# Target attention on eight cores: the first transfer split in two, the first keys issued later, ten warm-up matmuls

### What is the reference?

```python
att_in = concatenate([qe, keys, qe - keys, qe * keys], axis=-1)   # 1024 x 200 x 512
h = relu(att_in @ W1 + b1)                                       # 256 wide
h = relu(h @ W2 + b2)                                            # 128 wide
scores = (h @ W3 + b3)[..., 0]
scores = where(mask > 0, scores, -10000.0)
probs = softmax(scores) * (mask > 0)
probs = probs / max(probs.sum(-1), 1e-12)
user_interest = einsum('bn,bnd->bd', probs, keys)
```

### What was edited?

`first` is loaded in two transfers: all but the query block (448 KB), then the query block (128 KB). The bias product takes the difference block first, then waits for the query block; its two halves go to two PSUM banks. The first keys are issued on ScalarE's queue behind its first exponential, with its table load, instead of ahead of it. There are ten warm-up matmuls instead of eight. b3 is used on VectorE at step 8 instead of step 2.

```diff
-WARM_HEAD = 8
+WARM_HEAD = 10
...
-            sp.dma_start(first_sb[:], first).then_inc(first_loaded, 16)
+            sp.dma_start(first_sb[:, H1:], first[:, H1:]).then_inc(weights1_loaded, 16)
+            sp.dma_start(first_sb[:, 0:H1], first[:, 0:H1]).then_inc(query_weights_loaded, 16)
             sp.dma_start(second_sb[:], second).then_inc(second_loaded, 16)
...
+            act.wait_ge(window_cleared, 1)
+            nc.scalar.activation(first_exp[:], w3_window[:, MOST_ROWS:MOST_ROWS + 1], ACT.Exp)
             act.dma_start(keys[:, 0:CHUNKS[0]].rearrange("p a b -> p (a b)"), keys_t[:, 0:CHUNKS[0] * W]
                           ).then_inc(keys_loaded[0], 16)
-
-            act.wait_ge(window_cleared, 1)
-            nc.scalar.activation(first_exp[:], w3_window[:, MOST_ROWS:MOST_ROWS + 1], ACT.Exp)
...
-                nc.scalar.activation(biases[:, h], layer2_ps[:, 0, h * n_users:(h + 1) * n_users],
+                nc.scalar.activation(biases[:, h], layer2_ps[:, h, 0:n_users],
...
-            dve.wait_ge(first_loaded, 16)
+            dve.wait_ge(weights1_loaded, 16)
             nc.vector.tensor_tensor(key_weights[:], w1_k, w1_diff, ALU.subtract).then_inc(key_weights_ready, 1)
...
-                if t == 2:
+                if t == GROUPS[0]:
                     find_masked_score()
-                if t == GROUPS[0]:
                     make_first_rows()
...
-                pe.wait_ge(first_loaded, 16)
-                for h in range(HALVES):
-                    for w in (w1_q, w1_diff):
-                        last = nc.tensor.matmul(layer2_ps[:, 0, h * n_users:(h + 1) * n_users],
-                                                w[:, h * P:(h + 1) * P], queries, start=w is w1_q, stop=w is w1_diff)
+                pe.wait_ge(weights1_loaded, 16)
+                for w in (w1_diff, w1_q):
+                    if w is w1_q:
+                        pe.wait_ge(query_weights_loaded, 16)
+                    for h in range(HALVES):
+                        last = nc.tensor.matmul(layer2_ps[:, h, 0:n_users], w[:, h * P:(h + 1) * P], queries,
+                                                start=w is w1_diff, stop=w is w1_q)
```

More of the change, by code:

```diff
@@ L207, in target_attention_kernel @@
         score_ps = psum("score_ps", [P, SCORE_BUFS, 512])
-        first_loaded = sem("first_loaded")
+        weights1_loaded = sem("weights1_loaded")
+        query_weights_loaded = sem("query_weights_loaded")
         second_loaded = sem("second_loaded")
```

### What did one profiled run look like?

How to read it: one execution, slowest core, us unless ns; L and a number is a source line. 1 busy time by engine, 2 the same in 40 slices (tenths; PEclk the granted TensorE clock), 3 DMA queues, 4 the chain that set the end, 5 groups by cost and what they waited for, 6 DMA issues and landing times.

```text
span 193.7 us, 3687 instructions; the slowest of 8 cores (189.1 to 193.7 us)
## 1 busy us (share of the span) xinstructions
PE 183.5 (95%) x1077; PEld 168.5 (87%) x1077; DVE 175.3 (90%) x536; ACT 170.7 (88%) x433; POOL 7.8 (4%) x12
## 2 busy tenths in 40 slices
PE   7399999999999999999999999999999999999970
PEld 7398999979998899979997999979998999798430
DVE  0358999998999999999999999999999999988695
ACT  3049999968999799999999999999999999999585
POOL 2000000000000000000000000000000000000173
PEclk9999999999999999999999999999999999999997
DMA  6779999999083007600460029200750084004900
GB/s 136 171 221 303 343 344 333 323 338 325 40 197 149 0 3 107 242 0 1 76 268 3 2 17 237 98 0 3 135 208 5 3 179 165 0 0 31 323 2 3
DMA packets 7891, 25.84 MB, mean 133 GB/s; under 512 B 1480, under 2 KB 2240, under 8 KB 7872
## 3 DMA queue, kind: packets, MB, share of 16 engines
q1 hardware_dynamic: 7728, 25.41, 44.1%
q10 hardware_dynamic: 144, 0.20, 0.6%
HBM read 25.46 MB, written 0.16 MB: 132 GB/s over the span
## 4 chain that ended last, share of the span: by engine, by line
PE 88%; DMA 4%; POOL 3%; ACT 1%; DVE 1%; issue 1%; POOLq 0%; ACTq 0%; DVEq 0%
PE layer_ps L721 46%; PE layer_ps L743 35%; PE score_ps L759 6%; DMA first_sb<-first 4%; POOL spread L406 3%; PE layer_ps L707 1%; ACT hidden L444 1%; DVE spread L625 1%; POOLq L150 0%; ACT spread L467 0%; DVE kept L599 0%; ACT exps L477 0%; DVE pooled L640 0%; DVE kept L613 0%; ACTq L150 0%
## 5 line engine op out<-in xcount | busy, mean ns | idle before, releaser
L444 ACT ACTIVATE hidden<-layer_ps,biases 128x200 f32<-128x200 f32 x256 | 94.7, 526 | 8.1 <-PE layer_ps L721 7.8
L721 PE MATMUL layer_ps<-keys,user_weights 128*128 128x200 f32 x512 | 99.6, 339 | 0.2 <-ACT hidden L444 0.2
L721 PEld LDWEIGHTS layer_ps<-keys,user_weights 128*128 128x128 f32 x512 | 90.1, 193 | 5.1 <-issue 4.4
L558 DVE TENSOR_TENSOR hidden_low<-hidden,hidden_high 128x800 fp32r<-128x800 f32 x62 | 61.3, 988 | 1.9 <-ACT hidden_high L453 1.6
L453 ACT CAST hidden_high<-hidden 128x800 fp32r<-128x800 f32 x61 | 59.8, 980 | 0.6
L541 DVE SCALAR_TENSOR_TENSOR user_weights<-first_sb,key_weights 128x256 f32<-128x256 f32 x128 | 56.0, 480 | 0.0
L743 PE MATMUL layer_ps<-hidden_high,w_high 128*128 128x400 f32 x124 | 51.5, 415 | 0.0
L743 PE MATMUL layer_ps<-hidden_low,w_high 128*128 128x400 f32 x124 | 42.8, 345 | 0.0
L743 PE MATMUL layer_ps<-hidden_high,w_low 128*128 128x400 f32 x124 | 42.7, 344 | 0.0
L459 ACT ACTIVATE hidden<-layer_ps,second_sb 128x400 f32<-128x400 f32 x48 | 35.6, 742 | 1.5 <-PE layer_ps L743 1.5
L625 DVE SCALAR_TENSOR_TENSOR spread<-keys,spread 128x200 f32<-128x200 f32 x98 | 31.7, 363 | 0.0
(11 more groups left out here) (45 smaller groups left out, 69.4 us busy)
## 6 DMA issues: line engine op xcount, KB each, us to landing
keys<-keys_t SPq DMA_DIRECT2D x15, 800.0 KB, 20.8
spread<-kept_dram SPq DMA_DIRECT2D x28, 402.0 KB, 6.0
keys<-keys_t SPq DMA_DIRECT2D x3, 200.0 KB, 8.9
first_sb<-first SPq DMA_DIRECT2D x1, 576.0 KB, 7.2
mask_int<-mask SPq DMA_DIRECT2D x28, 3.1 KB
kept_dram<-kept SPq DMA_DIRECT2D x28, 3.1 KB
keys<-keys_t ACTq DMA_DIRECT2D x1, 200.0 KB, 7.3
second_sb<-second SPq DMA_DIRECT2D x1, 129.5 KB, 7.7
```

The lines of the kernel that those rows point to most:

```text
L444: last = nc.scalar.activation(hidden1[:, b, h, users(s)], layer1_ps[:, ps, h, users(s)], ACT.Relu, bias=biases[:, h, user:user + 1])
L558: nc.vector.tensor_tensor(hidden1_low[:, b], hidden1[:, pair % HIDDEN1_BUFS], hidden1_high[:, b].bitcast(F32), ALU.subtract).then_inc(low1 ...
L721: last = nc.tensor.matmul(layer1_ps[:, ps, h, users(s)], user_weights[:, b, s, h * P:(h + 1) * P], keys[:, pair, users(s)], start=True, st ...
```

### What were the times without the change?

| what | value |
|---|---|
| time, median of 3 runs (lowest to highest) | 195.27 us (195.22 to 196.15) |
| the profiled execution's own time | 196.0 us |
| its span on the slowest core (5); all cores | 193.7 us; 189.1 to 193.7 us |
| busy on core 5: PE, DVE, ACT | 183.5, 175.3, 170.7 us |
| chain that ended last: PE | 88% of the span |
| `first`: issued once, 576 KB | 7.2 us from issue to landing |
| keys of pair 0 on ScalarE's queue, 200 KB | 7.3 us from issue to landing |
| `second`, 129.5 KB | 7.7 us from issue to landing |

### What happened to the run time?

Run time went down by 0.77%.

| | before | after |
|---|---|---|
| time, median | 195.54 us (195.22 to 196.15, 5 runs) | 194.25 us (194.14 to 194.54, 5 runs) |
| ratio to before, 95% interval | | 0.9923 (0.99 to 0.9946) |
| spans of the cores in the traced execution | 189.1 to 193.7 us | 188.9 to 191.8 us |

The kernel is 0.8% faster, by 1.3 us; 3.2 us were forecast, and 194.25 us lies just above the range given. Slow executions, in most of which two or more cores ran at a mean granted clock of about 0.85, are left out of every number from here on.

The account below looks back on a forecast made before the run. The prediction took the slowest core's start to set the time: its second layer would begin at 14.4 us, some 3.2 us before 17.66 us, with nothing later hiding the gain. It forecast 192.1 us, range 190.8 to 194.0 us.

Parts of the forecast that it names:

- nothing later in the kernel hides its start: Whole kernel after the start: cores 5 and 1 end 176.0 and 176.1 us after beginning their second layer.
- TensorE's pace: Bias product to second layer: core 5 takes 9.71 us, core 1 7.32 us; pace and what follows are worth 2.4 us.
- the prediction's numbers: Slowest core's start: bias product ends near 8.2 us, core 1's 6.2 us onward gives a second layer at 14.4 us.
- the forecast of the start's worth: Slowest core's second layer starts at 14.4 us, some 3.2 us before 17.66 us.
- The sum: Counts the slowest core's start alone: its second layer begins some 3.2 us sooner.
- The landing of the first transfer: At the start: 448 KB instead of 576 KB, no keys beside its beginning, 1 to 1.5 us off its landing.
- Two more warm-up matmuls: Ahead of the bias product: at 0.47 us each, warm-up ends at 5.8 us, idle falls from 3.1 to about 1 us.
- The wait for b3: VectorE before masked_score at 13.43 us, after 1.9 us idle: a faster start would have met it; later use removes it.
- The way to a slower end: First keys, issued at about 2.7 us, land after 10 us; TensorE idles, falls to the slow pace: 196.3 us.

### Why was the prediction wrong in size, and right in direction?

**The main cause: a later wait took part of the gain back.** The prediction said that nothing later in the kernel hides its start, because two cores of the kernel before each ended 176 us after TensorE began their second layer. In the changed kernel that held for four cores of eight. The other four ended 176.9 to 178.5 us after it: near 55 us, at its first pooling (the sum of the keys by their softmax weights), VectorE waited 1.51 to 2.95 us for the spread, the copy of those weights on all partitions. The weights first go to DRAM as rows, on the same queue as the keys and behind them, and the keys' stream ends between 47 and 49 us in both kernels. On core 2 of the changed kernel the rows took 5.4 us to land, issued at 44.9 us; on core 5 of the kernel before 2.8 us, issued at 49.3 us. With two loads of keys issued behind the spread instead of ahead of it, the rows took 2.1 to 2.4 us, the wait was gone on all eight cores, and spans of 191.0 us or more fell from 18 of 40 to 3 of 40. The same edit in the kernel before changed nothing measurable (ratio 0.9979, 0.995 to 1.0008). The Trainium skill, "DMA: Bandwidth & Descriptors", section "Two DMAs through the same engine are not ordered", says that within one queue of one DMA engine descriptors start in order. The trace agrees: with the keys ahead, 5.4 us; with them behind, 2.1 us.

That nothing later hides the start was drawn from a trace in which it happened to hold. The early core of the kernel before, core 1, had 9.1 us between the issue of its rows and its first pooling; the rows took 4.5 us and the first quarter of the spread 4.1 us, so the spread came half a microsecond ahead of its use. On the cores that waited in the changed kernel the two took 10.7 to 12.1 us.

**Beside it, TensorE's pace.** The prediction had TensorE of the slowest core run fast once its idle time ahead of the bias product (the query's part of the first layer) shrank. In the traced execution of the changed kernel that idle time shrank to 0.55 us on core 1, the slowest, and its eight bias instructions still took 2.16 us, where 1.16 us is the fast pace; its second layer began at 14.90 us instead of 14.4 us. The kernel before shows the same: core 0 idled 2.60 us there and took 1.16 us, core 4 idled 1.08 us and took 2.08 us. So the idle time alone doesn't set the pace, and what does was not settled. Against the 190.45 us that the prediction's numbers give (14.4 us and 176.05 us), core 1 ended at 191.8 us: 0.5 us of that is the later start, 0.85 us was lost behind it, with the wait for the spread.

With the wait for the spread gone, three executions of five still had one core of 191.5 us, with a mean granted clock of 0.983 to 0.984, and the middle of the slowest cores hardly moved (191.5 us, from 191.7 us). On the one of these cores that was traced, TensorE idled 1.82 us for the query weights, was granted 0.50 of its clock (1.2 GHz) from 8 to 11 us, and began the second layer at 15.43 us. With the loads moved and four more warm-up matmuls, three executions of four took 192.15 to 192.45 us, with a slowest core of 190.4 to 190.6 us; the fourth took 194.85 us, with a core of 193.0 us whose mean granted clock was 0.983. Three slowest cores near the predicted 190.45 us fit the forecast of the start's worth where nothing is lost, but these executions weren't traced, and the longer warm-up was not run without the moved loads. How the lost gain splits between the wait and the pace stays open beyond core 1 above.

**The other part of the miss: an untypical core.** The sum took 3.2 us off a slowest core of 193.7 us. Other executions of the kernel before have slowest cores of about 193.0 us (the middle of those run beside the experiments). From 193.0 to 191.7 us, the middle of the changed kernel's five, is 1.3 us, the measured gain; from 193.0 to 190.45 us would have been 2.5 us. So about 0.7 us of the 1.9 us that are missing were never there, and some 1.2 us (191.7 less 190.45 us) were lost by the wait and the pace.

**The landing of the first transfer.** It came sooner than the estimate of 1 to 1.5 us: VectorE could use it at 5.65 to 7.93 us before and at 3.89 to 6.22 us after, 2.3 us between the medians. The bias product did not begin its second half sooner for it, since the query weights came at 6.4 to 7.6 us on the cores where the trace shows its two halves apart; the estimate for them was 7.2 us. On the slowest core the bias product ended at 8.4 us, where 8.2 us was forecast.

**The parts of the change.** Two more warm-up matmuls were to shorten the idle time; on seven of eight cores the first transfer was there before they ended, and with eight instead of ten the kernel took 194.16 and 194.42 us, no measurable difference. The wait for b3 (the last bias of the scores), which the prediction said a faster start would meet, was real: 0.99 to 3.26 us on VectorE with b3 used at step 2 again. But that kernel took 193.30 to 194.37 us, no more than the changed kernel. With the first keys issued ahead of the exponential again the ratio to before was 0.9965 (0.994 to 0.9991) instead of 0.9923 (0.99 to 0.9946): the largest effect of a part that was measured, though the intervals overlap. The split of the transfer was not run alone.

**The way to a slower end** was that the first keys, issued only at 2.7 us, would land after 10 us. They were issued at 1.08 us, while ScalarE's table load ahead of them ran from 0.73 to 2.01 us and the exponential started at 2.03 us: neither held the issue back. They landed some 4 to 6 us later, and TensorE waited for the first pair's keys on no core.

### What carries over to other kernels?

Before a gain at the start is carried to the end, look for streams with a schedule of their own, here a prefetch whose queue stays full to 47 to 49 us however early the start is, and for small transfers that are issued behind it: an early core runs into its tail. Compare start with end on every core, not on the slowest alone, and take the slowest core from several executions. A wait that a trace shows, as b3's here, may cost nothing at the end while another core or a later wait sets it.

### What did the runs show of the hardware?

- 0.35 us between two issues moved a landing by more than that. With the first keys issued together with the weights, each on its own queue, both took 4.4 to 6.3 us; issued 0.35 us later, they left the weights to land in 3.1 to 5.5 us.
- TensorE's slow pace is not always in the granted clock. On core 5 of the kernel before, the column says 1.00 from 7 to 14 us, yet the bias product's eight instructions took 2.08 us where core 1, also at 1.00, took 1.16 us. The Trainium skill, "TensorE: Matmul & The Clock Gate", section "What's actually happening", has it that the throttled clock is the default and that activity releases it. The rows agree as far as they go: all eight cores ran the warm-up of the kernel before at 221 to 237 ns an instruction (128 columns), against 145 ns in core 1's bias product behind it (the same form), and on six cores of the changed kernel the second half of the bias product ran at 178 to 205 ns.
- A fall that does show: 1.82 and 1.88 us of idling inside the bias product, on two cores, were each followed by 2 to 3 us at 0.50 of the clock; 1.71 us on a third core was not.
- A broadcast of one group's rows is 1.6 MB written, in four transfers of 402 KB. The first of the four to land took 3.8 to 6.2 us from its issue and the slowest 6.4 to 9.0 us, over the eight cores of either kernel; in the windows of core 2 it moved 117 to 146 GB/s from 52 to 56 us with little else under way on that core. Why it is not faster was not tried.
